# Four-layer graph network kernel: when the count matrix's panels are copied and the rows looked up, and norms in two halves

### Which function is being tuned?

```python
edge_index = jnp.stack([src, dst])
h = jnp.maximum(_layernorm(x, axis=-1), 0.0)
x = x + _L0_gnn_ref(h, edge_index, W, a, ln_gamma, ln_beta)          # softmax over edges, then LayerNorm
h = jnp.maximum(_layernorm(x, axis=-1), 0.0)
x = x + _L1_gnn_ref(h, edge_attr_8, edge_attr_64, edge_weight, ...)  # two MLPs per edge, 4 heads
h = jnp.maximum(_layernorm(x, axis=-1), 0.0)
x = x + _L2_gnn_ref(h, W, a_src, a_dst, b, src, dst)                 # softmax over edges, leaky_relu
h = jnp.maximum(_layernorm(x, axis=-1), 0.0)
x = x + _L3_gnn_ref(h, attn_w, src, dst)                             # softmax over edges, elu
```

### What does the change do?

Copies inside the loop move from steps 233 + 16g + 4i (panel g, quarter i) to 237 + 16g + 2i. A quarter's store is issued at step 240 + 16g + 4i; those from step 360 on go to SyncE's queue. The look-ups get four more buffers, in the place of the flush buffers, and are counted behind the last panel; the projection's copies move behind panel `INSIDE + 3`. All norms, the residual sums and the ELU run on node blocks 0 to 13, then 14 to 24, and the transposes, placings and gathered sums are awaited by half. The barrier between layers 2 and 3 goes. The diff, cut:

```diff
+HALVES = ((0, 14), (14, NB))
...
+        found += [arena[:, NP + i * W:NP + (i + 1) * W].bitcast(I32) for i in range(4)]
+        NF = len(found)
...
-            return 4 * (58 + 4 * g + i) + 1
+            return 4 * (59 + 4 * g) + 1 + 2 * i
+
+        def stored_after(g, i):
+
+            return 4 * (60 + 4 * g + i)
...
-            for g in range(INSIDE, PANELS):
+            for g in range(PANELS):
                 for i in range(4):
-                    store_panel(g, i)
+                    if stored_after(g, i) >= SL:
+                        store_panel(g, i)
...
-                    if b >= 3:
-                        pool.wait_ge(row_counted, b - 2)
-                    pool.indirect_dma_start(out=found[b % 3], out_offset=None, in_=dst_in,
-                                            in_offset=bass.IndirectOffsetOnAxis(ap=row_i[:, b:b + 1], axis=0)).then_inc(row_found[b % 3], 16)
-
-            for g in range(INSIDE + 3):
+                    if b >= NF:
+                        pool.wait_ge(row_counted, b - NF + 1)
+                    pool.indirect_dma_start(out=found[b % NF], out_offset=None, in_=dst_in,
+                                            in_offset=bass.IndirectOffsetOnAxis(ap=row_i[:, b:b + 1], axis=0)).then_inc(row_found[b % NF], 16)
+
+            for g in range(INSIDE + 4):
                 gather_panel(g)
             pool.wait_ge(placed_zeroed, 16 * -(-W * D // CROW))
             pool.wait_ge(table_out, 16)
+            landed(SL // 4 - 1)
             pool.wait_ge(rows_ready, 1)
-            find_rows(0, 3)
-            gather_panel(INSIDE + 3)
-            find_rows(3, 9)
+            find_rows(0, NF)
             gather_panel(INSIDE + 4)
-            find_rows(9, NB)
+            find_rows(NF, NB)
...
-            pool.wait_ge(h_ready, 2)
             for b in range(NB):
+                if b in (0, HALVES[1][0]):
+                    pool.wait_ge(h_ready, 3 if b == 0 else 4)
...
-                                        in_offset=bass.IndirectOffsetOnAxis(ap=end_i[:, b:b + 1], axis=0)).then_inc(sums_in, 16)
+                                        in_offset=bass.IndirectOffsetOnAxis(ap=end_i[:, b:b + 1], axis=0)).then_inc(sums_in[b >= HALVES[1][0]], 16)
...
-                pe.wait_ge(h_ready, layer + 1)
                 for b in range(NB):
-                    last = pe.transpose(ps[b // 4][0:D, (b % 4) * P:(b % 4 + 1) * P], h[:, b, :], ident)
+                    if b in (0, HALVES[1][0]):
+                        pe.wait_ge(h_ready, 2 * layer + (1 if b == 0 else 2))
+                    last = pe.transpose(ps[(4 + b // 4) % 8][0:D, (b % 4) * P:(b % 4 + 1) * P], h[:, b, :], ident)
...
-            stores = {min(copied_after(g, i) + 4, SL - 1): (g, i) for g in range(INSIDE) for i in range(4)}
-            assert max(stores) < SL
+
+            stores = {stored_after(g, i): (g, i) for g in range(INSIDE) for i in range(4)}
...
+            def norm(src, dest, n, part, relu=0):
+
+                r = slice(*HALVES[part])
+                do(V.tensor_reduce(out=stat[:, 0, r], in_=src[:, r, :], op=ALU.add, axis=AX))
+                do(V.tensor_scalar(stat[:, 1, r], stat[:, 0, r], 1.0 / D, None, ALU.mult))
+                do(V.tensor_tensor(dest[:, r, :], src[:, r, :], bc(stat[:, 1, r]), ALU.subtract))
+                do(V.tensor_tensor(tmp_n[:, r, :], dest[:, r, :], dest[:, r, :], ALU.mult))
+                V.tensor_reduce(out=stat[:, 2, r], in_=tmp_n[:, r, :], op=ALU.add, axis=AX).then_inc(ln_var, 1)
                 dve.wait_ge(ln_std, n)
-                do(V.reciprocal(out=stat[:, 0, :], in_=stat[:, 3, :]))
-                do(V.tensor_tensor(dest, dest, bc(stat[:, 0, :]), ALU.mult))
+                do(V.reciprocal(out=stat[:, 0, r], in_=stat[:, 3, r]))
+                do(V.tensor_tensor(dest[:, r, :], dest[:, r, :], bc(stat[:, 0, r]), ALU.mult))
                 if relu:
-                    V.tensor_scalar(dest, dest, 0.0, None, ALU.max).then_inc(h_ready, 1)
+                    V.tensor_scalar(dest[:, r, :], dest[:, r, :], 0.0, None, ALU.max).then_inc(h_ready, 1)
                     dve.wait_ge(h_ready, relu)
...
-            count_rows(0, 6)
             for i in range(4):
                 copy_panel(INSIDE + 2, i)
-            count_rows(6, 9)
-            node_stage(0, 0)
+            for part in range(2):
+                norm(x, h, 1 + part, part, 1 + part)
             for i in range(4):
                 copy_panel(INSIDE + 3, i)
-            count_rows(9, 15)
+            projections(0)
             for i in range(4):
                 copy_panel(INSIDE + 4, i)
-            count_rows(15, NB)
+            for b in range(NB):
+                dve.wait_ge(row_found[b % NF], 16 * (b // NF + 1))
+                at(row_counted, b, dve)
+                V.scalar_tensor_tensor(junk_b, found[b % NF], nid[:, b:b + 1], ones[:, 0:1].to_broadcast([P, W]),
+                                       ALU.is_le, ALU.mult, accum_out=cnt_in[:, b:b + 1]).then_inc(row_counted, 1)
...
+                collect(0, D, part)
+                do(V.tensor_tensor(h[:, r, :], agg[:, r, 0:D], feat[:, r, :], ALU.add))
+                norm(h, h, 3 + 2 * part, part)
+                do(V.tensor_tensor(h[:, r, :], h[:, r, :], row_bc(gamb[:, :]).to_broadcast(row), ALU.mult))
+                do(V.tensor_tensor(h[:, r, :], h[:, r, :], row_bc(betb[:, :]).to_broadcast(row), ALU.add))
+                do(V.tensor_tensor(x[:, r, :], x[:, r, :], h[:, r, :], ALU.add))
+                norm(x, h, 4 + 2 * part, part, 3 + part)
...
-            dve.wait_ge(sums_in, NB * 16)
-            do(V.tensor_tensor(got, got, bc(exist[:, :]), ALU.mult))
-            do(V.tensor_tensor(x[:, :, :], x[:, :, :], got, ALU.add))
-            barrier(dve, 5)
+            for part in range(2):
+                r = slice(*HALVES[part])
+                dve.wait_ge(sums_in[part], (r.stop - r.start) * 16)
+                do(V.tensor_tensor(got[:, r, :], got[:, r, :], bc(exist[:, r]), ALU.mult))
+                do(V.tensor_tensor(x[:, r, :], x[:, r, :], got[:, r, :], ALU.add))
+                if part:
+                    barrier(dve, 5)
+                norm(x, h, 7 + part, part, 5 + part)
...
```

More of the change, by code:

```diff
@@ L321, in build @@
         first_in = [sem(f"first_in{i}") for i in range(2)]
-        row_found = [sem(f"row_found{i}") for i in range(3)]
+        row_found = [sem(f"row_found{i}") for i in range(NF)]
         row_counted = sem("row_counted")
@@ L366, in build @@
         run_out = [sem(f"run_out{i}") for i in range(2)]
-        carry_out, sums_in = sem("carry_out"), sem("sums_in")
+        carry_out, sums_in = sem("carry_out"), [sem(f"sums_in{i}") for i in range(2)]
         x_ready, x_out = sem("x_ready"), sem("x_out")
@@ L445, in flush, with store_panel @@
                 sp.dma_start(slots_v[:, bass.ds(q * 4, 4), :], fbuf[par]).then_inc(flushed[par], 16)
+            def store_panel(g, i):
+                lo, n, _ = panel(g)
+                cols = min(n * WD, N - lo * WD)
+                b, nb = QUARTERS[i]
+                sp.wait_ge(relaid_sb, 4 * g + i + 1)
+                sp.dma_start(c_cols[:, b:b + nb, lo * WD:lo * WD + cols],
+                             relaid[i][:, 0:nb * n * WD].rearrange("p (b f) -> p b f", b=nb)[:, :, 0:cols]).then_inc(relaid_out[i], 16)
             for i in range(SL // 8):
@@ L453, in _ @@
                     sp.dma_start(placed_v[:, lo:lo + n], zeros[:, 0:n]).then_inc(placed_zeroed, 16)
-            def store_panel(g, i):
-                lo, n, _ = panel(g)
-                cols = min(n * WD, N - lo * WD)
-                b, nb = QUARTERS[i]
-                sp.wait_ge(relaid_sb, 4 * g + i + 1)
-                sp.dma_start(c_cols[:, b:b + nb, lo * WD:lo * WD + cols],
-                             relaid[i][:, 0:nb * n * WD].rearrange("p (b f) -> p b f", b=nb)[:, :, 0:cols]).then_inc(relaid_out[i], 16)
-            for g in range(INSIDE, PANELS):
+            for g in range(PANELS):
                 for i in range(4):
-                    store_panel(g, i)
+                    if stored_after(g, i) >= SL:
+                        store_panel(g, i)
             for i in range(4):
@@ L582, in _ @@
                 p1_load(par, par)
-            sp.wait_ge(h_ready, 2)
+            sp.wait_ge(h_ready, 4)
             sp.dma_start(h_table[0:NP, :].rearrange("(b p) f -> p b f", p=P), h[:, :, :]).then_inc(table_out, 16)
@@ L641, in _ @@
             for k, layer in enumerate((2, 3)):
+                if k:
+                    sp.wait_ge(pv_done, PV * 2)
                 load_pass(mask_rows, mask4, mask_in, maxed, NB * k)
                 load_pass(c_rows, ctile, c_in, p_ready, NB * (1 + k))
-                barrier(sp, 6 + k)
+            barrier(sp, 6)
             sp.wait_ge(x_ready, 1)
@@ L769, in _ @@
                 pool.indirect_dma_start(out=got[:, b, :], out_offset=None, in_=run_rows,
```

(97 more changed lines are left out.)

### What does the profiler show before the change?

The page is one execution under the profiler, slowest core; times in us unless marked ns, Lnnn a source line. Parts: engine busy times, 40 slices in busy tenths (PEclk is TensorE's granted clock), DMA queues, the critical chain, the costliest instruction groups (busy, mean ns, idle before and its releaser), DMA issues. The chain is left out here.

```text
span 4505.7 us, 66927 instructions
## 1 busy us (share of the span) xinstructions
PE 3315.2 (74%) x20105; PEld 1477.1 (33%) x20105; DVE 3811.3 (85%) x6835; ACT 2138.5 (47%) x4380; POOL 1855.8 (41%) x3682
## 2 busy tenths in 40 slices
PE   5555553246569999999991699999999997157166
PEld 2111111111134444444440244444444443122122
DVE  8999987499868888888888788888888886799898
ACT  6999884067423343333340244444444442066076
POOL 0000334400076776777770366666666665000000
PEclk9999887577779999999995799999999998589589
DMA  4654899866345555555550233333333332445545
GB/s 174 256 208 159 280 287 288 247 227 205 116 112 145 140 142 148 138 144 147 144 139 14 61 92 91 92 92 93 93 93 93 92 91 66 160 179 197 197 165 178
DMA packets 404532, 674.29 MB, mean 150 GB/s; under 512 B 71581, under 2 KB 317917, under 8 KB 392529
## 3 DMA queue, kind: packets, MB, share of 16 engines
q1 hardware_dynamic: 338384, 566.65, 38.8%
q0 software_dynamic: 39680, 78.78, 7.0%
q10 hardware_dynamic: 26112, 24.58, 1.8%
HBM read 398.98 MB, written 270.79 MB: 149 GB/s over the span
## 5 line engine op out<-in xcount | busy, mean ns | idle before, releaser
L713 POOL DMA_INDIRECT arena<-h_table,gidx x808 | 783.9, 970 | 311.4 <-issue 236.0
L810 PE MATMUL banks<-arena 128*128 128x500 bf16 x1440 | 392.8, 400 | 308.6 <-DVE arena L1428 177.0
L1717 DVE TENSOR_TENSOR arena<-banks,arena 128x512 f32<-128x512 f32 x808 | 536.7, 685 | 62.4 <-PE banks L903 42.7
L1837 DVE TENSOR_TENSOR arena<-banks,arena 128x512 f32<-128x512 f32 x808 | 518.6, 683 | 36.8 <-PE banks L1013 13.1
L1845 DVE TENSOR_TENSOR arena<-banks,arena 128x512 f32<-128x512 f32 x808 | 516.6, 681 | 0.3 <-PE banks L1019 0.3
L1142 ACT ACTIVATE arena<-arena,h 128x128 bf16<-128x128 f16 x1440 | 454.6, 386 | 90.1 <-DVE arena L1453 47.6
L1293 ACT ACTIVATE arena<-banks 64x256 f32<-64x256 f32 x808 | 305.1, 378 | 339.9 <-PE banks L1045 332.8
L1033 PE MATMUL banks<-arena 128*64 128x256 f32 x3232 | 437.9, 392 | 0.5 <-DVE arena L1847 0.5
L667 POOL DMA_INDIRECT arena<-slots,slot_i x157 | 169.9, 1082 | 651.3 <-DMA slots<-arena 612.5
L1019 PE MATMUL banks<-arena 64*128 64x512 f32 x1616 | 435.2, 616 | 1.5 <-DVE arena L1845 1.2
L909 PE MATMUL banks<-arena 128*64 128x256 f32 x3232 | 429.2, 387 | 0.0
(11 more groups left out here) (289 smaller groups left out, 6400.7 us busy)
## 6 DMA issues: line engine op xcount, KB each, us to landing
arena<-c_flat SPq DMA_DIRECT2D x75, 1562.5 KB, 6.8
slots<-arena SPq DMA_DIRECT2D x90, 1000.0 KB, 4.4
arena<-hs_dump SPq DMA_DIRECT2D x404, 128.0 KB
arena<-mask_rows SPq DMA_DIRECT2D x50, 781.2 KB, 4.3
arena<-in_edge_attr SPq DMA_DIRECT2D x202, 128.0 KB
arena<-placed SPq DMA_DIRECT2D x202, 128.0 KB
xs_dump<-arena SPq DMA_DIRECT2D x202, 128.0 KB
hs_dump<-arena SPq DMA_DIRECT2D x202, 128.0 KB
```

What stands on the lines that cost most here:

```text
L713: pool.indirect_dma_start(out=xs[par][:, k * D:(k + 1) * D], out_offset=None, in_=h_table, in_offset=bass.IndirectOffsetOnAxis(ap=gidx[par ...
L810: last = pe.matmul(ps[4 + r % 2][:, 0:BW], row_hot[r][:, k * P:(k + 1) * P], col_hot[r][:, k * BW:(k + 1) * BW], start=k == 0, stop=k == K ...
L1717: V.tensor_tensor(bt[j], ps[5 + j % 2][:, :], h2k[t % 2], ALU.mult).then_inc(bt_sb, 1)
L1837: V.tensor_tensor(dt_[j % 2], ps[3 + j % 2][:, :], xat[t % 3], ALU.mult).then_inc(dt_sb, 1)
```

### How long did it take before?

| | |
|---|---|
| median of 3 runs | 4504.2 us (4502.95 to 4504.42) |
| profiled execution, its own time / its span | 4507.54 us / 4505.7 us |
| VectorE (DVE) busy | 3811.3 us (85%) |
| TensorE (PE) busy | 3315.2 us (74%) |
| ScalarE (ACT) busy | 2138.5 us (47%) |
| GpSimd (POOL) busy | 1855.8 us (41%) |
| granted TensorE clock, mean (of full speed) | 0.893 |

### What was predicted before the run?

The prediction took VectorE to set the pace in the count loop, where the change acts first. Savings of 28 + 25 + 13 + 10 + 3 = 79 us took 4504 to 4425 us, range 4403 to 4453.

### What happened to the run time?

The edit saved 1.6% of the run time.

The changed kernel takes 4432.9 us (median of 4, 4431.3 to 4440.2) against 4504.3 us beside it: a ratio of 0.9843, 95% interval 0.9826 to 0.9860, or 71 us less (63 to 78). The profiled executions differ by 74.6 us (4505.7 to 4431.1). Forecast were 4425 us, range 4403 to 4453.

The account below looks back on a forecast made before the run.

Parts of the forecast that it names:

- The loop: Count loop: eight waits for gathered panels cost 31.3 us; copying the first quarter later was to save 28 us.
- copying four steps later covers the 3.9 us wait of each panel: Count loop: the first quarter's copy moves four steps later, about 7 us, which covers each panel's 3.9 us wait.
- What nearly full DMA engines cost: Count loop: stores get some seven steps before buffer reuse, DMA engines 90% busy; so 28 us counted of the 31.
- Behind the loop: After the count loop: row look-ups cost 49.5 us of waits; the last count ends near 871 us, 25 us less.
- The layout: Behind the loop: panel 10 at about 796 us, norms until 808, panel 12 at 835, then 25 counts of 1.2 us.
- In front of layer 1: Layer 0's norm: half the blocks go to GpSimd's placing while the other half is normed, about 13 us less.
- In front of layer 2: Half of 15 us of sums and norm hides behind the gathers, part of the transposes behind the second half: 10 us.
- Layer 3's start and the end: Layer 3's start and the final ELU: 3 us gained, net of the doubled small instructions.

### Why was the prediction right, and where its steps were off?

The main cause of the 71 us is that waits of VectorE for transfers went away in and behind the count loop: in the two traces 25.0 us in the loop and 23.4 us behind it. With the new steps of copies and stores alone the kernel took 4482.0 us, with the new order and seven look-up buffers alone 4485.2, and with the norms in halves alone 4493.7, each against 4508.3: 26, 23 and 15 us less.

- **The loop: 28 us forecast, 25 measured.** The step "copying four steps later covers the 3.9 us wait of each panel" held. With the new schedule the panel waits fell from 31.3 to 0 us. With the copies four steps earlier again and all else as in the changed kernel, they were 50.2 us and the kernel took 4485.8 instead of 4432.9 us. The size holds in the mean too: three traces of the old loop and three of the new one differ by 25.6 us, though one of the new ones, the kernel with nothing but the new steps, gained only 16.3 us in its loop.
- **What nearly full DMA engines cost: wrong place.** The forecast took 3 us off because a quarter's store might not be done when its buffer is needed again. VectorE never waited for that in the loop. It waited for the flush of its sum buffers instead: 7.1 us in the changed kernel, 12.1 with the new schedule alone, 4.7 with three look-up buffers, while the DMA share rose from 0.90 to 0.98. The page "DMA: Bandwidth & Descriptors" of the Trainium skill, section on queues, rings and completion order, says that each DMA engine takes turns between its queues packet by packet. No run here shows the turns. A flush of 1000 KB took 6.2 us at the median before and 6.9 us after, at 285 and 311 GB/s, which fits; but with the stores alone moved it took 7.3 us at 267 GB/s, so the load alone doesn't set it.
- **A cost the forecast didn't see.** The stores' new steps lengthen the panel waits. Moved alone, they raised them from 31.3 to 45.9 us and the kernel from 4505.4 to 4513.8 us (interval 4 to 13 us). With the later copies no panel is waited for; whether the new store steps then cost something in the waits for flushes was not run.
- **Behind the loop: 25 us forecast, 23.4 measured.** The layout (panels first, then 25 counts) held. The look-up waits fell from 49.5 to 4.1 us, while the waits for panels rose from 13.8 us in two to 30.9 us in four, and 12.3 us of waits for stores came up; the forecast had the first only as gaps in its layout and the second not at all. It didn't name a saving either: with the projection's copies behind a panel, their waits for TensorE fell from 13.2 to 1.5 us. Of the gain, 15.3 us hang on the seven buffers: with three the stage took 150.2 instead of 134.9 us. The other 8.1 are in the main the order. The halved norm and the new loop had about 2 us in it: with the order and the buffers alone the stage took 136.7 us.
- **In front of layer 1: 13 us forecast, 10.3 measured.** GpSimd sat idle for 16.6 us before it started to place instead of 28.3 us, as the first half came early, which is 11.7 us; its 25 placings and the work up to layer 1's first copy then took 1.4 us longer. All norms and sums between layer 0 and layer 1 took 35.4 us of VectorE in halves (1161.0 to 1196.3) against 30.9 whole (1209.9 to 1240.8), a price that the forecast put in nowhere but in layer 3. Here it was hidden: the second half was ready at 1196.3 us, and GpSimd issued the first placing of that half at 1200.0. What the forecast had too large is the lead of the first half, and the later 1.4 us it had at nothing.
- **In front of layer 2: 10 us forecast, 8.3 measured.** The half of sums and norm behind the last gather shrank from 15.1 us (3844.3 to 3859.4) to 8.0 (3777.8 to 3785.8). Of the transposes 14 ran early, which gave only 1.2 us.
- **Layer 3's start and the end: 3 us forecast, 0.5 measured.** The end gained 1.1 us. Layer 3's start lost 0.6 us: its norm and residual took 26.0 us in halves (4084.3 to 4110.3) against 24.6 whole (4158.3 to 4182.9), and only 0.9 us of that came back in the projection. The step's size was wrong at the end, and its sign in front of layer 3.
- **Not foreseen, and chance: layer 1 took 7.3 us less** between its first copy and its last gathered sums in this pair of traces (2568.0 to 2560.7 us). It is not the change: over all eight kernels this stretch lies between these two values, the kernel before has the longest and the changed kernel the shortest, and with the halves alone it took 2566.7 us.

So the total was right to 8 us (79 forecast, 71 measured). The steps themselves gave 67.5 us in the pair of traces (25.0, 23.4, 10.3, 8.3 and 0.5), each less than forecast; the rest of the 74.6 us between the profiled executions is about the 7.3 us of chance. That the total came so near is in this part luck.

### What carries over to other kernels?

Where an in-order engine waits a few us for a transfer at every round, moving its consumer later by a few steps of independent work takes most of the wait away: here 31.3 us of panel waits went and 7.1 us of waits for flushes came. Count the transfer's time from its trigger, and leave room, as moving other transfers shifts it (a panel's wait went from 3.9 to 5.7 us here). A chain of fetch and use needs as many buffers as its round trip is uses long: 6 us by 1.2 us ask for five or more, an estimate, as only three and seven were run. Splitting a chain of vector instructions in two pays where another engine has long work to start on the first half (32 us of placings), or where the first half can run while the second half's transfers are still coming (7.1 us in front of layer 2), and not where it shortens a hand-over of 1 or 2 us.

### What did the hardware show that was not expected?

Splitting has a fixed price for each instruction. A subtraction over 1600, 896 and 704 fp32 columns takes 1.83, 1.09 and 0.89 us: 1.04 ns for a column and 0.16 us for the instruction. The page "VectorE: DVE Perf Modes" of the Trainium skill, section on the TRN2 errata, gives (N + 151) / 0.96 ns for an fp32 add of two tensors; that is 1.82, 1.09 and 0.89 us, and the trace agrees.

But one form ran faster in one half. The leaky ReLU's scaling, one source of 65-word rows, in the kernel before,

```profile
4164.65 1.82 DVE L1937 TENSOR_SCALAR h<-agg 128x1600 f32<-128x1600 f32 x1
```

and after, blocks 0 to 13 and 14 to 24:

```profile
4088.19 0.63 DVE L1959 TENSOR_SCALAR h<-agg 128x896 f32<-128x896 f32 x1
...
4101.53 0.89 DVE L1959 TENSOR_SCALAR h<-agg 128x704 f32<-128x704 f32 x1
```

With 0.16 us taken off for the instruction, fourteen rows run at about half a ns for a column, eleven and twenty-five at one. It is not the size: the ReLU over 704 columns, whose source has no gaps between its rows, took 0.53 us.

```profile
4109.73 0.53 DVE L1547 TENSOR_SCALAR h<-h 128x704 f32<-128x704 f32 x1
```

The same page, section on what auto-detection checks, says that a one-source instruction gets the two-port mode if the outermost sizes of source and destination are both even or equal. In the trace the source of the scaling stands as 25, 14 or 11 rows of 64 and the destination as one run of 1600, 896 or 704 columns, so 14 rows fit and 11 and 25 don't. The three instructions of this form agree (L1959, L1964, L1969, each 0.63 and 0.89 us). A split into 14 and 11 rows thus got the fast rate for one half, and by the page's rule it was the evenness of the count; no run split at another row.
